# Flamingo-style block on eight cores: first operands in two loads, last queries projected inside the first maxima pass, values ahead of three keys' groups

## The chip, the cores and the metric

One Trainium2 chip, all 8 cores. Each core takes 2 of the 16 batches and runs the same program on them, without talking to the others. The metric is the device time of the slowest core in microseconds, for one execution.

## The reference

```
x = x + tanh(g_xattn) * xattn(layernorm(x), ctx_2048)
x = x + tanh(g_ffn)   * ffn(layernorm(x))

xattn:  q = concat(ctx, xn) @ Wq            # 32 heads of 8, per batch 128 x 256
        k, ssm_k = xn @ Wk, ctx @ Wsk       # 8 key heads, each shared by 4 query heads
        v, ssm_v = xn @ Wv, ctx @ Wsv
        scores = q k^T / sqrt(8) + alibi    # over both kinds of keys
        windows: 64 positions back (ctx keys), 32 back (own keys)
        o = softmax(scores) @ v ; o @ Wo
ffn:    q = x @ Wq ; 4 heads, two halves of 64
        top 8 of 128 keys for each half, top 8 of the 64 sums
        hidden = silu(x . e_down[i]) * relu(score) ; out = hidden @ e_up[i]
```

Everything is float32. `x` is (16, 128, 256), `ctx_2048` the same, and there are 2048 experts.

## The kernel before

The program is written per engine, with explicit semaphores; the order of the calls in each engine's part is the order of its instructions.

SP issues all loads, each with its own semaphore: `x_all`, then `first_sb` (the context of both batches, the context's half of `Wq`, the two key weights, a few constants and the identity), and after the wait for `x` the loads of `second_sb` (the rest of `Wq`, the value weights, the gates), `cb` (bfloat16 constants: masks, positions, slopes, an identity, rows for `m_cols`) and `wo_sb`; then the weights of the FFN one after another, each behind the landing of the one before.

TensorE first runs `keep_warm(16)`: 16 matmuls on a constant, whose result is not used. Then come the projections. A "group" `s` is batch `s // 2`, half of the heads `s % 2`: `ctx_project_q` and `ctx_project_k` do the context's part of the queries and keys of both batches, `project_q(s)` and `project_k(s)` add the part from `xn` for one group, `project_v(0)` does the values of batch 0. VectorE turns each projected query group into `q_own` (`spread_q`), ScalarE copies keys into `k_rep` (`k_copy`) and values into `v_near` and `v_far` (`v_copy`).

Attention is done in two passes of a group. `max_scores(s)` computes scores with queries on the partitions, for the row maxima only: first constants (mask and slopes, 8 matmuls of 512 columns), then 24 score matmuls. VectorE reduces them (`maxima(s)`, L494 to L505) and splits the result into bfloat16 columns `m_cols`; `turn_max(s)` transposes these on TensorE, VectorE copies them to `m_rows` (L509), and `scores(s)` computes the scores again with keys on the partitions, maxima subtracted. ScalarE takes the exponential, `times_v(s)` multiplies by the values.

PSUM is 8 banks in two tensors of 4. `b0_ps` holds the projections of queries, keys and values of the first stage and then the score tile of group 1, so that `max_scores(1)` may not begin before all queries, keys and the values of batch 0 have been copied out: it waits for `k_ready`, `q_ready` of all four groups and `v_ready`. `b1_ps` holds the transposes of `xn`, the warm-up's output and the score tile of group 0. `project_q(s)` and `project_k(s)` of batch 1 wait for the copy of the same half's group of batch 0, since they use the same bank.

The FFN (`query`, `sub_keys`, `hidden`, `coefficients`, `up_project`) follows; the change does not touch it.

Of the kernel before, what the change touches and what calls it, by code (L numbers as in the profile page):

```python
# [68 lines left out]
F_WK = F_WQ + KC * HID  # L69
F_SMALL = F_WK + 2 * KC * NKV * D  # L70
F_ALL = F_SMALL + C_ALL
# [9 lines left out]
B_MASK2 = B_SLOPE + NC * NJ * QB  # L81
# [3 lines left out]
B_ALL = B_ROWS + NC * 128  # L85


def program(nc, x, first, second, wo, fwq, keys_t, down_t, up, c_bf, c_iota, out):
    st = ExitStack()
    with st:  # L90
# [6 lines left out]
        def sem(name):  # L97
            return st.enter_context(nc.semaphore(name))
# [4 lines left out]
        first_sb = sb("first_sb", [128, F_ALL])  # L103
# [98 lines left out]
        up_ps = [b0_ps[:, 3, :], b0_ps[:, 0, :]]  # L202

        x_loaded = sem("x_loaded")
        first_loaded = sem("first_loaded")
        second_loaded = sem("second_loaded")
        cb_loaded = sem("cb_loaded")
        wo_loaded = sem("wo_loaded")
        iota_loaded = sem("iota_loaded")
        fwq_loaded = sem("fwq_loaded")  # L210
# [75 lines left out]
        @block.sync  # L286
        def _(sp):
            def load(dst, src, s):
                sp.dma_start(dst, src).then_inc(s, 16)

            load(x_all[:, :, :], x[:, :, :], x_loaded)
            load(first_sb[:, :], first[:, :], first_loaded)

            sp.wait_ge(x_loaded, 16)
            load(second_sb[:, :], second[:, :], second_loaded)
            load(cb[:, :], c_bf[:, :], cb_loaded)
            load(wo_sb[:, :, :], wo[:, :, :], wo_loaded)

            sp.wait_ge(wo_loaded, 16)
            load(iotas[:, :], c_iota[:, :], iota_loaded)  # L300
            load(keys_sb[:, :, :], keys_t[:, :, :], keys_loaded)
            sp.wait_ge(keys_loaded, 16)
            for k in range(KC):
                load(fwq_sb[:, k, :], fwq[128 * k:128 * k + 128, :], fwq_loaded)
                sp.wait_ge(fwq_loaded, 16 * (k + 1))
            for i in range(PARTS):
                es = slice(E // PARTS * i, E // PARTS * (i + 1))
                load(down_sb[:, :, es], down_t.rearrange("(k p) n -> p k n", p=128)[:, :, es], down_loaded)
                sp.wait_ge(down_loaded, 16 * (i + 1))
            for i in range(PARTS):  # L310
                a = slice(NI1 // PARTS * i, NI1 // PARTS * (i + 1))
                load(up_sb[:, a, :], up.rearrange("(a p) n -> p a n", p=128)[:, a], up_loaded)
                sp.wait_ge(up_loaded, 16 * (i + 1))
            for b in range(B):
                sp.wait_ge(y_ready, b + 1)
                sp.dma_start(out[b, :, :], x_in[b][:, :]).then_inc(out_stored, 16)
            sp.wait_ge(out_stored, 16 * B)

        @block.gpsimd
        def _(pool):  # L320
# [12 lines left out]
            pool.wait_ge(v_filled, 1)  # L333
            pool.memset(v_near[0:KB, :, 0, :, :], 0.0).then_inc(v_set, 1)
            pool.wait_ge(cb_loaded, 16)
            for s in range(NS):
                rows = cb[:, B_ROWS + 128 * (s % NC):B_ROWS + 128 * (s % NC) + 128]
                pool.tensor_copy(m_cols[s][:, :], rows).then_inc(cols_set, 1)
            pool.wait_ge(k_far_set, 1)
            for b in range(B):  # L340
                pool.wait_ge(k_ready, NC * (b + 1))
                for i, n in enumerate(FAR):
                    pool.tensor_copy(k_far[:, b, :, i, QB * i:QB * i + QB], k_rep[:, b, :, FAR[n]:FAR[n] + QB]).then_inc(k_far_set, 1)
            norm(0, var2_ready, var_eps2, rstd2, rstd2_ready)
            norm(1, var2_ready, var_eps2, rstd2, rstd2_ready)

        @block.scalar
        def _(act):
# [4 lines left out]
            def k_copy(s):  # L353
                b, c = divmod(s, NC)
                act.wait_ge(k_projected, s + 1)
                nc.scalar.copy(k_rep[:, b, c, KB:], k_ps[c][:, 256 * b:256 * b + 256]).then_inc(k_ready, 1)  # L356

            def v_copy(b):
                act.wait_ge(v_projected, b + 1)
                if b == 0:  # L360
                    act.wait_ge(v_set, 3)
                v = v_ps[b].rearrange("p (w h d) -> p w h d", w=NBLK, d=D)
                nc.scalar.copy(v_near[:, b, 1:NBLK, :, 0:D], v[:, 1:NBLK])
                nc.scalar.copy(v_near[KB:128, b, 0, :, 0:D], v[KB:128, 0])
# [47 lines left out]
            xn_copy(0)  # L412
            xn_copy(1)
            k_copy(0)
            k_copy(1)
            v_copy(0)
            k_copy(2)
            k_copy(3)
            act.wait_ge(second_loaded, 16)
# [25 lines left out]
        def _(dve):  # L445
# [219 lines left out]
            spread_q(0)  # L665
            spread_q(1)
            spread_q(2)
            maxima(0)
            spread_q(3)
            max_copy(0)  # L670
            maxima(1)
            max_copy(1)
# [36 lines left out]
        def _(pe):  # L709
# [4 lines left out]
                return nc.tensor.matmul(out, lhs, rhs, start=start, stop=stop, skip_group_check=True)  # L714

            def ctx_project_q():
                pe.wait_ge(first_loaded, 16)
                for c in range(NC):
                    for k in range(KC):
                        mm(q_ps[c], wq_sb[0][:, k, 128 * c:128 * c + 128], ctx_sb[:, :, k, :], start=(k == 0), stop=False)  # L720
# [65 lines left out]
            def max_scores(s, pieces=range(len(PIECES))):  # L786
                b, c = divmod(s, NC)
                rows = [slice(32 * g, 32 * g + 32) for g in range(NG4)]
                if 0 in pieces:
                    max_constants(s)  # L790
                for n, at, width, to in [PIECES[i] for i in pieces]:
                    for g, r in enumerate(rows):
                        last = mm(score_ps[s][:, g, to:to + width], q_own[r, b, c, n].rearrange("p j q -> p (j q)"), k_rep[r, b, c, at:at + width],
                                  start=False, stop=True)
                if len(PIECES) - 1 in pieces:
                    last.then_inc(max_filled, 1)

            def max_constants(s):
                b, c = divmod(s, NC)
                if s == 0:  # L800
                    pe.wait_ge(cb_loaded, 16)
                    pe.wait_ge(k_ready, 1)
                    pe.wait_ge(q_ready, 1)
                    pe.wait_ge(xn_t_ready, B)
                elif s == 1:

                    pe.wait_ge(k_ready, NS)
                    pe.wait_ge(q_ready, NS)
                    pe.wait_ge(v_ready, 1)
                else:  # L810
                    pe.wait_ge(exp_done, 2 if s == 2 else 6)
                rows = [slice(32 * g, 32 * g + 32) for g in range(NG4)]
                for g, r in enumerate(rows):
                    mm(score_ps[s][:, g, :], cb[r, B_EYE:B_EYE + 128], cb[r, B_MASK1:B_MASK1 + 512], start=True, stop=False)
                for g, r in enumerate(rows):
                    mm(score_ps[s][:, g, :], cb[r, B_SLOPE + 128 * c:B_SLOPE + 128 * c + 128], cb[r, B_KPOS1:B_KPOS1 + 512], start=False, stop=False)

            def turn_max(s):
                pe.wait_ge(max_split, s + 1)
                nc.tensor.transpose(score_ps[s][:, 0, 0:64].bitcast(BF16), m_cols[s][:, :], cb[:, B_IDENT:B_IDENT + 128]).then_inc(max_turned, 1)  # L820

            def scores(s, parts=range(2)):
# [156 lines left out]
                if NI1 - 1 in groups:  # L979
                    last.then_inc(up_done, 1)  # L980

            keep_warm(16)
            ctx_project_q()
            transpose_xn(0)
            transpose_xn(1)
# [2 lines left out]
            project_k(0)  # L988
            project_q(1)
            project_q(2)  # L990
            max_scores(0)
            project_q(3)
            project_k(1)
            project_v(0)
            project_k(2)
            project_k(3)
            turn_max(0)
            max_scores(1)
            scores(0)
            turn_max(1)  # L1000
            scores(1)
            max_scores(2)
            times_v(0)
            times_v(1)
# [5 lines left out]
            scores(2, (1,))  # L1010
            project_o(0)
            project_v(1)
            max_scores(3, range(3))
            transpose_xn2(0)
            max_scores(3, range(3, 6))
# [144 lines left out]
```

## Time and profile before

| | |
|---|---|
| three runs, us | 96.38, 97.49, 96.92 (median 96.92) |
| the profiled execution, us | 96.58 |
| its span on the slowest core (core 1), us | 94.7 |
| spans of the 8 cores, us | 93.7 to 94.7 |
| TensorE busy (matmul / weight load) | 91% / 76% |
| VectorE, ScalarE, GpSimd busy | 63%, 29%, 7% |
| loads | 7.63 MB in 28% of the 16 engines' time |

The span runs from the first to the last instruction of a core; the execution's own time holds some 2 us more around it. Busy shares are means over stages that differ: TensorE is busy nearly throughout, but in the first 8 us with the warm-up, and it waits in the attention stage for other engines. Times in the rows below are microseconds from the start of the span.

### The profile page before, as it was taken

The numbers are of one execution on the slowest core, as the hardware profiler recorded it, in microseconds if no ns is written. First come the engines' busy times: TensorE is split into PE (matmuls) and PEld (weight loads), VectorE is DVE, ScalarE is ACT, GpSimd is POOL, SyncE is SP. The second block draws the span as 40 slices with busy tenths as digits, with TensorE's granted clock in tenths as the row PEclk, the third lists the DMA queues.
The fourth block names the chain that finished last, engine by engine and source line by source line (L and its number), as shares of the span: only waits on it lengthen the run. The fifth ranks groups of instructions, "written<-read, shape, count | busy, mean of one in ns | idle before, by whom it ended". The sixth has DMA issues, their size and how long they took to land.

```text
span 94.7 us, 3503 instructions; the slowest of 8 cores (93.7 to 94.7 us)
## 1 busy us (share of the span) xinstructions
PE 85.8 (91%) x1564; PEld 72.3 (76%) x1564; DVE 59.6 (63%) x209; ACT 27.7 (29%) x51; POOL 6.9 (7%) x20
## 2 busy tenths in 40 slices
PE   6997999978599999898999989699999998999980
PEld 2326889867599787697998979498999986888860
DVE  4363065919308764286968696996999999952010
ACT  6200210521654208515486342434222200000000
POOL 7160120110000000200000000200000000000000
PEclk9999999999999999999999999999999999999999
DMA  0979442233321340333034303432320000001001
GB/s 22 257 208 299 186 80 90 95 116 111 118 94 29 106 112 10 118 111 102 16 111 111 94 23 111 111 107 50 97 86 10 0 0 0 7 7 55 0 0 55
DMA packets 5950, 7.84 MB, mean 83 GB/s; under 512 B 432, under 2 KB 4912, under 8 KB 5936
## 3 DMA queue, kind: packets, MB, share of 16 engines
q1 hardware_dynamic: 5936, 7.63, 28.0%
q8 instruction: 12, 0.20, 1.0%
q14 instruction: 2, 0.02, 0.1%
HBM read 7.36 MB, written 0.26 MB: 81 GB/s over the span
## 4 chain that ended last, share of the span: by engine, by line
PE 40%; DVE 24%; issue 22%; DMA 7%; ACT 3%; POOLq 1%; POOL 1%; SPq 0%
PE b_ps L714 21%; PE b_ps L978 10%; DMA first_sb<-first 7%; DVE m_neg L498 3%; DVE top_i L560 2%; PE b_ps L915 2%; DVE top_s L551 2%; DVE hs L647 1%; DVE m_neg L497 1%; DVE hs L642 1%; PE b_ps L929 1%; DVE probs L629 1%; PE b_ps L900 1%; DVE probs L282 1%; PE b_ps L885 1%
## 5 line engine op out<-in xcount | busy, mean ns | idle before, releaser
L947 PE MATMUL b_ps<-xn_t,down_sb 128*128 128x128 f32 x128 | 16.4, 279 | 0.0
L947 PEld LDWEIGHTS b_ps<-xn_t,down_sb 128*128 128x128 f32 x128 | 15.1, 192 | 0.6 <-issue 0.4
L978 PE MATMUL b_ps<-up_sb,hs 128*128 128x256 f32 x64 | 14.6, 383 | 0.0
L978 PEld LDWEIGHTS b_ps<-up_sb,hs 128*128 128x128 f32 x64 | 11.8, 190 | 1.8 <-issue 0.3
L374 ACT ACTIVATE probs<-b_ps 128x1024 f32<-128x1024 f32 x8 | 7.9, 1023 | 10.6 <-PE b_ps L714 10.6
L407 ACT ACTIVATE hs<-b_ps 128x512 f32<-128x512 f32 x8 | 4.8, 599 | 11.5 <-PE b_ps L947 11.5
L496 DVE TENSOR_REDUCE m_neg<-b_ps 128x4 f32<-128x256 f32 x4 | 1.7, 426 | 8.5 <-PE b_ps L714 8.5
L776 PE MATMUL b_ps<-const-bfloat16-1.0 128*128 128x512 bf16 x16 | 6.1, 564 | 0.8 <-PEq L1147 0.8
L714 PEld LDWEIGHTS b_ps<-k_rep,q_own 32*128 32x128 f32 x192 | 6.1, 186 | 0.7 <-issue 0.2
L714 PE MATMUL b_ps<-q_own,k_rep 32*128 32x128 f32 x128 | 5.5, 285 | 0.6 <-DVE m_rows L509 0.6
L714 PE MATMUL b_ps<-k_rep,q_own 32*128 32x128 f32 (+2 forms) x192 | 6.0, 265 | 0.0
L498 DVE TENSOR_REDUCE m_neg<-b_ps 128x8 f32<-128x1280 f32 x4 | 5.9, 1479 | 0.0
L776 PEld LDWEIGHTS b_ps<-const-bfloat16-1.0 128*128 128x128 bf16 x16 | 2.1, 134 | 4.3 <-issue 4.1
L328 POOL TENSOR_TENSOR rstd<-var_eps,half_neg 128x1 f32<-128x1 f32 x4 | 2.3, 578 | 40.6 <-DVE var_eps L462 40.5
L714 PEld LDWEIGHTS b_ps<-q_own,k_rep 32*128 32x128 f32 x128 | 4.3, 186 | 1.2 <-DVE m_rows L509 0.9
L490 DVE TENSOR_TENSOR q_own<-b_ps,first_sb 128x512 f32<-128x512 f32 x4 | 2.7, 688 | 4.0 <-PE b_ps L714 4.0
L653 DVE SCALAR_TENSOR_TENSOR x_all<-b_ps,second_sb,x_all 128x256 f32<-128x256 f32 x2 | 1.0, 478 | 6.3 <-PE b_ps L978 6.3
L714 PE MATMUL b_ps<-cb 32*128 32x512 bf16 (+2 forms) x64 | 4.0, 323 | 0.6 <-ACT k_rep L356 0.6
L915 PE MATMUL b_ps<-xn_t,fwq_sb 128*128 128x128 f32 x32 | 4.1, 281 | 0.5 <-ACT xn_t L391 0.5
L714 PE MATMUL b_ps<-probs,v_near 128*32 128x128 f32 x128 | 4.3, 275 | 0.0
L915 PEld LDWEIGHTS b_ps<-xn_t,fwq_sb 128*128 128x128 f32 x32 | 3.7, 191 | 0.7 <-ACT xn_t L391 0.7
L560 DVE FIND_INDEX8 top_i<-top_s,sims 128x8 uint32<-128x128 f32 x16 | 4.3, 283 | 0.0
(109 smaller groups left out, 140.0 us busy)
## 6 DMA issues: line engine op xcount, KB each, us to landing
down_sb<-down_t SPq DMA_DIRECT2D x8, 256.0 KB, 3.2
up_sb<-up SPq DMA_DIRECT2D x8, 256.0 KB, 2.8
first_sb<-first SPq DMA_DIRECT2D x1, 710.0 KB, 6.6
cb<-c_bf SPq DMA_DIRECT2D x1, 640.0 KB, 7.3
fwq_sb<-fwq SPq DMA_DIRECT2D x2, 256.0 KB, 2.7
second_sb<-second SPq DMA_DIRECT2D x1, 385.0 KB, 5.4
x_all<-x SPq DMA_DIRECT2D x1, 256.0 KB, 3.0
wo_sb<-wo SPq DMA_DIRECT2D x1, 256.0 KB, 7.4
```

Source lines behind the costliest of these rows:

```text
L328: pool.tensor_tensor(rstd[b][:, :], var_eps[b][:, :], half_neg[:, :], ALU.pow).then_inc(rstd_sem, 1)
L374: nc.scalar.activation(probs[b][:, kv:kv + 2, :], score_ps[s][:, 2 * pair:2 * pair + 2, :], ACT.Exp).then_inc(exp_done, 1)
L407: nc.scalar.activation(hs[b][:, 4 * c:4 * c + 4, :].rearrange("p a t -> p (a t)"), h_ps[c], ACT.Silu).then_inc(hs_ready, 1)
L490: v.tensor_tensor(q_own[:, b, c], q.unsqueeze(2).broadcast_to([128, NBLK, NJ, QB]), own_rows.unsqueeze(1).unsqueeze(3).broadcast_to([128, ...
L498: link(v.tensor_reduce(m_neg[s][:, :, 2:4], src[:, :, 192:512].rearrange("p g (n k) -> p g n k", n=2), AX_X, ALU.max, negate=True))
L551: best[half].append(mark(v.max(top_s[b][:, half, h], sims[b][:, half, h])))
L560: last = v.max_index(top_i[:, half, h], top_s[b][:, half, h], sims[b][:, half, h])
L714: return nc.tensor.matmul(out, lhs, rhs, start=start, stop=stop, skip_group_check=True)
L776: nc.tensor.matmul(to, one.broadcast_to([128, 128]), one.broadcast_to([128, 512]), start=True, stop=True)
L915: last = nc.tensor.matmul(fq_ps[b][h // 2][:, h % 2 * T:(h % 2 + 1) * T], fwq_sb[:, k, h * 128:(h + 1) * 128], xn2_t[b][:, k, :], start=(k ...
L947: last = nc.tensor.matmul(h_ps[c][:, i * T:(i + 1) * T], down_sb[:, k, a * NK:(a + 1) * NK], xn2_t[b][:, k, :], start=(k == 0), stop=(k == ...
L978: last = nc.tensor.matmul(up_ps[b][:, 0:HID], hs[b][:, a, :], up_sb[:, a, :], start=(a == 0), stop=(a == NI1 - 1))
```

## The change

SP loads `first_sb` in two pieces with a semaphore each (`ctx_loaded` for the columns up to `F_WK`, which are the context and the context's half of `Wq`; `first_loaded` for the rest), and `cb` in two pieces (`cb_loaded[0]` up to `B_MASK2`, `cb_loaded[1]` for the rest). `ctx_project_q` waits for the first piece of `first_sb` only. The constants of the maxima passes wait for the first piece of `cb`; GpSimd's `m_cols` copies and `turn_max(0)` wait for the second. The warm-up has 14 matmuls, not 16. `max_constants(s)` is called on its own, ahead of `max_scores(s)`.

```
 load(x_all[:, :, :], x[:, :, :], x_loaded)
-load(first_sb[:, :], first[:, :], first_loaded)
+load(first_sb[:, 0:F_WK], first[:, 0:F_WK], ctx_loaded)
+load(first_sb[:, F_WK:F_ALL], first[:, F_WK:F_ALL], first_loaded)

 sp.wait_ge(x_loaded, 16)
 load(second_sb[:, :], second[:, :], second_loaded)
-load(cb[:, :], c_bf[:, :], cb_loaded)
+load(cb[:, 0:B_MASK2], c_bf[:, 0:B_MASK2], cb_loaded[0])
+load(cb[:, B_MASK2:B_ALL], c_bf[:, B_MASK2:B_ALL], cb_loaded[1])
...
 # GpSimd, ahead of the m_cols copies
-pool.wait_ge(cb_loaded, 16)
+pool.wait_ge(cb_loaded[1], 16)
...
 # ScalarE
 k_copy(0)
+v_copy(0)
 k_copy(1)
-v_copy(0)
 k_copy(2)
...
 # VectorE
 spread_q(2)
+spread_q(3)
 maxima(0)
-spread_q(3)
 max_copy(0)
...
 def ctx_project_q():
-    pe.wait_ge(first_loaded, 16)
+    pe.wait_ge(ctx_loaded, 16)
...
 def max_scores(s, pieces=range(len(PIECES))):
-    if 0 in pieces:
-        max_constants(s)
...
 def max_constants(s):
     if s == 0:
-        pe.wait_ge(cb_loaded, 16)
+        pe.wait_ge(cb_loaded[0], 16)
...
 def turn_max(s):
     pe.wait_ge(max_split, s + 1)
+    if s == 0:
+        pe.wait_ge(cb_loaded[1], 16)
...
 # TensorE
-keep_warm(16)
+keep_warm(14)
...
 project_q(2)
+max_constants(0)
+project_q(3)
 max_scores(0)
-project_q(3)
+project_v(0)
 project_k(1)
-project_v(0)
 project_k(2)
 project_k(3)
+max_constants(1)
 turn_max(0)
 max_scores(1)
 scores(0)
 turn_max(1)
 scores(1)
+max_constants(2)
 max_scores(2)
...
+max_constants(3)
 max_scores(3, range(3))
```

On TensorE, around the first maxima pass, the order before was as follows. The rows that read `xn_t,second_sb` are query projections, `xn_t,wk_rep` a keys' group, `cb` the constants, `k_rep,q_own` the score matmuls, and `second_sb,first_sb` opens the values.

```order
L714 MATMUL b_ps<-xn_t,second_sb 128x128 [waits q_ready,xn_t_ready]
L714 MATMUL b_ps<-xn_t,second_sb 128x128
L714 MATMUL b_ps<-cb 128x512 [waits q_ready,xn_t_ready,k_ready,cb_loaded]
L714 MATMUL b_ps<-cb 128x512 x7
L714 MATMUL b_ps<-k_rep,q_own 128x64 x4
L714 MATMUL b_ps<-k_rep,q_own 128x128 x8
L714 MATMUL b_ps<-k_rep,q_own 128x32 x4
L714 MATMUL b_ps<-k_rep,q_own 128x128 x4
L714 MATMUL b_ps<-xn_t,second_sb 128x128 [waits q_ready,xn_t_ready]
L714 MATMUL b_ps<-xn_t,second_sb 128x128
L714 MATMUL b_ps<-xn_t,wk_rep 128x4x32 [waits xn_t_ready]
L714 MATMUL b_ps<-second_sb,first_sb 32x64 [waits q_ready,second_loaded]
```

The same place in the changed kernel:

```order
L717 MATMUL b_ps<-xn_t,second_sb 128x128 [waits q_ready,xn_t_ready]
L717 MATMUL b_ps<-xn_t,second_sb 128x128
L717 MATMUL b_ps<-cb 128x512 [waits q_ready,xn_t_ready,k_ready,cb_loaded0]
L717 MATMUL b_ps<-cb 128x512 x7
L717 MATMUL b_ps<-xn_t,second_sb 128x128 [waits q_ready,xn_t_ready]
L717 MATMUL b_ps<-xn_t,second_sb 128x128
L717 MATMUL b_ps<-k_rep,q_own 128x64 x4
L717 MATMUL b_ps<-k_rep,q_own 128x128 x8
L717 MATMUL b_ps<-k_rep,q_own 128x32 x4
L717 MATMUL b_ps<-k_rep,q_own 128x128 x4
L717 MATMUL b_ps<-second_sb,first_sb 32x64 [waits q_ready,second_loaded]
```

The last query projection now stands between the constants and the score matmuls, and the values follow these directly; the keys' group that stood ahead of the values stands behind them.

On TensorE, from the last two keys' groups to the second maxima pass, before:

```order
L714 MATMUL b_ps<-xn_t,wk_rep 128x4x32 [waits k_ready,xn_t_ready]
L714 MATMUL b_ps<-xn_t,wk_rep 128x4x32
L820 MATMUL b_ps<-cb,m_cols 128x128 [waits max_split]
L714 MATMUL b_ps<-cb 128x512 [waits v_ready,q_ready,k_ready]
L714 MATMUL b_ps<-cb 128x512 x7
L714 MATMUL b_ps<-k_rep,q_own 128x64 x4
```

And in the changed kernel:

```order
L717 MATMUL b_ps<-xn_t,wk_rep 128x4x32 [waits k_ready,xn_t_ready]
L717 MATMUL b_ps<-xn_t,wk_rep 128x4x32
L717 MATMUL b_ps<-cb 128x512 [waits v_ready,q_ready,k_ready]
L717 MATMUL b_ps<-cb 128x512 x7
L823 MATMUL b_ps<-cb,m_cols 128x128 [waits cb_loaded1,max_split]
L717 MATMUL b_ps<-k_rep,q_own 128x64 x4
```

The transpose of the first maxima (L820, now L823) has moved behind the constants of the second pass.

On ScalarE, the copies out of the projections, before:

```order
L356 COPY k_rep<-b0_ps 128x256 [waits k_projected] x2
L363 COPY v_near<-b0_ps 128x24x8 [waits v_set,v_projected]
L364 COPY v_near<-b0_ps 64x8x8
L366 COPY v_far<-b0_ps 32x8x8 x2
L356 COPY k_rep<-b0_ps 128x256 [waits k_projected] x2
```

And in the changed kernel:

```order
L359 COPY k_rep<-b0_ps 128x256 [waits k_projected]
L366 COPY v_near<-b0_ps 128x24x8 [waits v_set,v_projected]
L367 COPY v_near<-b0_ps 64x8x8
L369 COPY v_far<-b0_ps 32x8x8 x2
L359 COPY k_rep<-b0_ps 128x256 [waits k_projected] x3
```

One copy of keys moved from ahead of the values' four copies to behind them.

## Rows read from the trace of the kernel before

**Rows 1.** Spans of the cores and their mean granted clock.
```profile
core 1: 94.7 us, clock 0.999
...
core 7: 94.6 us, clock 1.000
```

**Rows 2.** Chain that ended last, core 1: start, length (us), what.
```profile
1.17 6.55 DMA first_sb<-first
...
17.88 0.32 ACT v_near L363
...
18.86 0.66 ACT k_rep L356 x2
...
19.57 1.92 PE b_ps L714 x56
```

**Rows 3.** Timeline of core 1: start, length, engine, line, what [idle before].
```profile
0.77 6.12 PE L776 MATMUL b_ps<-const-bfloat16-1.0 128*128 128x512 bf16 x16 [0.77 <-PEq L1147]
...
3.75 0.43 DVE L460 BATCH_NORM_STATS2 stats<-x_all 128x6 f32<-128x256 f32 x1 [1.54 <-DMA x_all<-x]
...
4.56 2.33 PE L776 MATMUL b_ps<-const-bfloat16-1.0 128*128 128x512 bf16 x7
...
7.76 1.99 PE L714 MATMUL b_ps<-first_sb 128*128 128x256 f32 x8 [0.87 <-DMA first_sb<-first]
...
11.43 1.00 POOL L338 COPY m_cols<-cb 128x128 bf16<-128x128 bf16 x4 [5.00 <-DMA cb<-c_bf]
...
11.76 0.61 PE L714 MATMUL b_ps<-xn_t,second_sb 128*128 128x128 f32 x4
...
12.40 0.69 DVE L490 TENSOR_TENSOR q_own<-b_ps,first_sb 128x512 f32<-128x512 f32 x1 [3.76 <-PE b_ps L714]
...
13.86 0.61 PE L714 MATMUL b_ps<-cb 32*128 32x512 bf16 x8
14.30 1.43 PE L714 MATMUL b_ps<-k_rep,q_own 32*128 32x64 f32 x48
...
15.65 0.71 PE L714 MATMUL b_ps<-xn_t,second_sb 128*128 128x128 f32 x4
...
15.80 0.42 DVE L496 TENSOR_REDUCE m_neg<-b_ps 128x4 f32<-128x256 f32 x1 [1.15 <-PE b_ps L714]
...
16.74 0.24 PE L714 MATMUL b_ps<-second_sb,first_sb 128*32 128x64 f32 x1
...
18.46 0.17 DVE L505 TENSOR_TENSOR m_cols<-m_neg,m_cols 128x16 bf16<-128x16 f32 x1
...
74.45 4.91 PE L978 MATMUL b_ps<-up_sb,hs 128*128 128x256 f32 x22
```

**Rows 4.** Loads, core 1: SP's issues of `up_sb`; one load's issue to landing.
```profile
46.62 21.07 SPq L289 DMA_DIRECT2D up_sb<-up  x8
...
second_sb<-second SPq DMA_DIRECT2D x1, 385.0 KB, 5.4
```

**Rows 5.** Stretches of core 1: engines' busy times, clock, DMA share, last number GB/s.
```profile
0.00:5.60 5.60, 4.83 (x12) 1.75 (x13) 2.77 (x10) 2.33 (x2) 3.03 (x9) 1.00 0.59 135
0.00:6.50 6.50, 5.73 (x15) 2.07 (x16) 3.41 (x11) 2.33 (x2) 3.85 (x10) 1.00 0.66 158
```

**Rows 6.** Core 7: the same stretches, and its timeline of TensorE.
```profile
0.00:5.60 5.60, 4.83 (x12) 1.75 (x13) 2.35 (x9) 2.33 (x2) 2.73 (x8) 1.00 0.63 137
...
0.00:6.60 6.60, 5.83 (x16) 2.08 (x16) 3.09 (x11) 2.33 (x2) 3.62 (x10) 1.00 0.68 154
...
7.20 1.99 PE L714 MATMUL b_ps<-first_sb 128*128 128x256 f32 x8 [0.28 <-DMA first_sb<-first]
```

**Rows 7.** Timeline of core 5, warm-up: matmuls (PE) and weight loads (PEld).
```profile
4.57 2.62 PE L776 MATMUL b_ps<-const-bfloat16-1.0 128*128 128x512 bf16 x7
...
6.27 0.15 PEld L776 LDWEIGHTS b_ps<-const-bfloat16-1.0 128*128 128x128 bf16 x1 [0.28 <-issue]
6.59 0.10 PEld L776 LDWEIGHTS b_ps<-const-bfloat16-1.0 128*128 128x128 bf16 x1 [0.17 <-issue]
```

More of the change, by code:

```diff
@@ L204, in program @@
         x_loaded = sem("x_loaded")
+        ctx_loaded = sem("ctx_loaded")
         first_loaded = sem("first_loaded")
         second_loaded = sem("second_loaded")
-        cb_loaded = sem("cb_loaded")
+        cb_loaded = [sem("cb_loaded0"), sem("cb_loaded1")]
         wo_loaded = sem("wo_loaded")
@@ L291, in _ @@
             load(x_all[:, :, :], x[:, :, :], x_loaded)
-            load(first_sb[:, :], first[:, :], first_loaded)
+            load(first_sb[:, 0:F_WK], first[:, 0:F_WK], ctx_loaded)
+            load(first_sb[:, F_WK:F_ALL], first[:, F_WK:F_ALL], first_loaded)
             sp.wait_ge(x_loaded, 16)
             load(second_sb[:, :], second[:, :], second_loaded)
-            load(cb[:, :], c_bf[:, :], cb_loaded)
+            load(cb[:, 0:B_MASK2], c_bf[:, 0:B_MASK2], cb_loaded[0])
+            load(cb[:, B_MASK2:B_ALL], c_bf[:, B_MASK2:B_ALL], cb_loaded[1])
             load(wo_sb[:, :, :], wo[:, :, :], wo_loaded)
@@ L334, in _ @@
             pool.memset(v_near[0:KB, :, 0, :, :], 0.0).then_inc(v_set, 1)
-            pool.wait_ge(cb_loaded, 16)
+            pool.wait_ge(cb_loaded[1], 16)
             for s in range(NS):
@@ L414, in _ @@
             k_copy(0)
+            v_copy(0)
             k_copy(1)
-            v_copy(0)
             k_copy(2)
@@ L667, in _ @@
             spread_q(2)
+            spread_q(3)
             maxima(0)
-            spread_q(3)
             max_copy(0)
@@ L716, in ctx_project_q @@
             def ctx_project_q():
-                pe.wait_ge(first_loaded, 16)
+                pe.wait_ge(ctx_loaded, 16)
                 for c in range(NC):
@@ L788, in max_scores @@
                 rows = [slice(32 * g, 32 * g + 32) for g in range(NG4)]
-                if 0 in pieces:
-                    max_constants(s)
                 for n, at, width, to in [PIECES[i] for i in pieces]:
@@ L800, in max_constants @@
                 if s == 0:
-                    pe.wait_ge(cb_loaded, 16)
+                    pe.wait_ge(cb_loaded[0], 16)
                     pe.wait_ge(k_ready, 1)
@@ L819, in turn_max @@
                 pe.wait_ge(max_split, s + 1)
+                if s == 0:
+                    pe.wait_ge(cb_loaded[1], 16)
                 nc.tensor.transpose(score_ps[s][:, 0, 0:64].bitcast(BF16), m_cols[s][:, :], cb[:, B_IDENT:B_IDENT + 128]).then_inc(max_turned, 1)
@@ L980, in up_project @@
                     last.then_inc(up_done, 1)
-            keep_warm(16)
+            keep_warm(14)
             ctx_project_q()
@@ L990, in _ @@
             project_q(2)
+            max_constants(0)
+            project_q(3)
             max_scores(0)
-            project_q(3)
+            project_v(0)
             project_k(1)
-            project_v(0)
             project_k(2)
             project_k(3)
+            max_constants(1)
             turn_max(0)
@@ L1001, in _ @@
             scores(1)
+            max_constants(2)
             max_scores(2)
@@ L1012, in _ @@
             project_v(1)
+            max_constants(3)
             max_scores(3, range(3))
```

## The prediction

> **What bounds the kernel now.** I read the cores first: core 1 is the slowest, core 7 is 0.1 us behind it [rows 1]. Then the chain of waits of core 1. It starts with the load of `first_sb`, issued at 1.17 us and landed 6.55 us later; TensorE projects until the values are done; ScalarE copies the values from 17.88 and the last two keys' groups from 18.86 to 19.52; TensorE makes the second maxima pass from 19.57 to 21.49, and VectorE waits for it [rows 2]. So three things set this stage: when the first operands land, how much TensorE work stands ahead of the first reduction, and the chain "values projected, values copied, last keys copied". Before 7.76 TensorE only keeps warm, until 6.89, and then waits 0.87 us for `first_sb` [rows 3].
>
> Does a gain here reach the end? From that reduction on the order of all engines is the same in both kernels, and every link of the chain is another engine. The only other clock is SP's stream of weights: its last `up_sb` load is issued by 67.69 [rows 4], and TensorE opens that projection at 74.45 [rows 3]. With 6.8 us for one 256 KB load, a gain or loss at 21.49 should reach the end one for one.
>
> **Term 1, the first load split.** `first` is 128 x 1420 floats (0.727 MB) a core; its first 1024 columns are 0.524 MB and hold all that `ctx_project_q` reads. With `x` (0.262 MB) ahead, the bytes that must be in before TensorE can start fall from 0.989 to 0.786 MB. Core 1 had moved 135 x 5.6 = 0.756 MB at 5.6 us and 158 x 6.5 = 1.027 MB at 6.5 [rows 5]; so 0.786 is passed near 5.75 and 0.989 near 6.35. A landing trails its bytes: `first_sb` landed at 7.72, so 1.37 behind in core 1. Core 7 moved 137 x 5.6 = 0.767 MB by 5.6 and 154 x 6.6 = 1.016 MB by 6.6, passed 0.786 near 5.7 and 0.989 near 6.5, and started on `first_sb` at 7.20, 0.7 behind [rows 6]. These two lags are my bounds. Core 1's new piece lands between 5.75 + 0.7 = 6.45 and 5.75 + 1.37 = 7.1; I take the middle, 6.8, so TensorE starts 7.76 - 6.8 = 0.96 earlier. Core 7's lands between 6.4 and 7.1; near its own lag, 6.6, so 0.6 earlier. A floor stands under this: the warm-up. Two matmuls fewer take 0.4 us off at the upper clock and 0.85 at the lower, so core 1's end at 6.89 moves to about 6.45, and core 5's, at 7.19 [rows 7], to between 6.35 and 6.8.
>
> The Trainium skill, "DMA: Bandwidth & Descriptors", section "Anatomy of one DMA — SWDGE (gpsimd) path", fits a DMA by a fixed 2.0 us plus its bytes at 436 GB/s. That is for another issue path than SP's, but as an estimate 0.203 MB fewer would save 0.47 us, and the whole change 0.2. The rows of this trace move 135 to 158 GB/s up to here, with all eight cores loading; they give more.
>
> The second piece has cover. The transposes want its identity 1.83 us after the context's queries start, at 8.4 to 8.6, against 7.7 if it lands when the whole did. Should the extra load cost 0.4 us, it is still in time. `second_sb` is issued when `x` is in, 3.75 [rows 3], landed 5.4 later [rows 4], at 9.15, and is wanted at 11.76 - 0.96 = 10.8. The whole `cb` was in at 11.43, and the first constants at 13.86 [rows 3] go to 12.9: splitting `cb` frees nothing that is waited for. The two extra issues on SP fall ahead of its wait for `x` and into a full queue; `wo_sb`, 0.4 later at most, is needed late. All of this at nothing; if the identity were 1 us late, 0.1 to 0.3 of the gain would go.
>
> **Term 2, the last queries inside the first pass.** Before, constants at 13.86, scores at 14.30 for 1.35, then `project_q(3)` at 15.65 for 0.55; VectorE starts to reduce at 15.80, 1.50 after the first score matmul [rows 3]. After, `project_q(3)` stands between constants and scores: scores start at 14.85 - S, where S is term 1's gain, and the reduction at 16.35 - S, 15.39 in core 1. The spread of those queries (0.69 us [rows 3]) falls into the 1.15 us that VectorE idles ahead of the reduction. The reduction's last write of columns ends 2.83 after its start (15.80 to 18.63 [rows 3]): 19.18 - S.
>
> **Term 3, values ahead of three keys' groups.** After, scores end and values start at 16.20 - S. Before, they started at 16.74 [rows 3]; their copies began 1.14 later (17.88) and took 0.98 [rows 2]. So the copies end at 18.32 - S. But `k_copy(1)` is now queued behind them on ScalarE, and `project_k(3)` waits for it, as both use one bank: one copy 0.33 (half of 0.66 [rows 2]), 18.65 - S; 0.05 to TensorE; a projection and its hand-over 0.64 (11.76 to 12.40 [rows 3]), 19.34 - S; the last copy 0.33 and 0.05 more: the second pass begins at 19.72 - S, where it was 19.57. **A new wait, 0.15 us net**, is the price: a copy and a projection, formerly hidden under the values, stand in the chain, and eat what the values' earlier start gives.
>
> In that pass `turn_max(0)` now stands between constants and scores. It takes some 0.10 of TensorE; its columns are ready at 19.18 - S, ahead of its turn at 20.16 - S, so it doesn't stall, and who waits for it, `scores(0)`, comes after the pass anyway. Sum: gain S - 0.15 - 0.10 = S - 0.25. Core 1: 0.96 - 0.25 = 0.71, span 94.0. Core 7: 0.60 - 0.25 = 0.35, span 94.25. The slowest core decides: 94.7 falls to 94.2, **gain 0.5 us**.
>
> **Against the times.** The profiled execution took 96.58 us with its span of 94.7, so it would be 96.1 after. The other three runs of before are 96.38, 96.92 (their median) and 97.49; all four average 96.84, 0.26 above the profiled one. For such runs I predict 96.84 - 0.5 = **96.3 us**.
>
> **Rivals.**
> - *The context lands late.* For it: the landing trails the bytes by up to 1.37 us, which may be the queue's slowest engine and no matter of size. Against: 0.2 MB fewer are ahead of it. With S near 0.4 the gain is 0.15: 96.7. The page's fit above would land here. Chance 0.18.
> - *More is gained.* All cores start at the warm-up's end, 6.4 to 6.45, and the copies of term 3 are through sooner, so that its 0.25 vanishes: core 1 gains 1.3, core 7 0.8, the slowest between them: 95.5 to 96.0. For it: 6.45 is core 1's early bound. Against: it needs both. Chance 0.18.
> - *TensorE's clock: slower than before.* The warm-up has two matmuls fewer and the first real work comes up to 1 us earlier. Nine of the sixteen, of 512 columns each, start in the 3.79 us from 0.77 to 4.56: 0.42 us each, so 1.2 GHz; the last seven take 2.33 us in core 1 and 2.62 in core 5 [rows 3, 7], so the rise to 2.4 GHz falls among them. Should it come only after `ctx_project_q`, those 1.83 us double: 96.3 + 1.8 = 98.1. From 0.5 us of work at 1.2 GHz the gain is gone, from 1.5 us it is slower by 1%. Against: even in core 5 the last warm-up load stands 0.32 behind the one before, at 6.59 [rows 7], so the rise was near 6.5, about when the new work begins; and 0.87 us of idle in core 1 did not bring the clock down. Chance 0.07. The Trainium skill, "TensorE: Matmul & The Clock Gate", Part 1, has idleness throttle the clock and busy time release it, at a moment that varies from run to run; by cores 1 and 5 the trace agrees.
>
> **How the numbers follow.** The forecast, a gain of 0.2 to 0.8 (96.0 to 96.6), has 0.57. The range 95.4 to 97.1 takes in the first two rivals and 0.3 to 0.4 for the scatter of runs; the clock stays out. 1% of 96.92 is 0.97 us, about what a measurement can tell from no change. Faster by more: the second rival, 0.18, and the forecast's edge, 0.03, so 0.21. Slower: 0.08, the clock and some scatter. Within 1%: 0.71.
>
> **What would show it.** Right: `ctx_project_q` starts at 6.4 to 7.0 in all cores; core 1's first reduction at 15.4; the second pass still waits for ScalarE's last `k_rep` copy, with TensorE idle on both sides of `project_k(3)`; VectorE's second reduction near 20.8. Wrong: the start at 7.3 or later; matmuls of `ctx_project_q` at half speed; a wait for the identity at the first transpose, or for `cb`; or idle time of VectorE after the second reduction that the old trace doesn't have, which would say that the gain did not carry.

## The result, and the profile after

| | before | changed kernel |
|---|---|---|
| median of 42 runs each, us | 97.13 | 97.63 |
| ratio to before, with its 95% interval | | 1.0053 [1.0037, 1.0069] |
| the profiled execution, us | 96.58 | 98.05 |
| span of its slowest core, us | 94.7 (core 1) | 96.2 (core 3) |
| spans of the 8 cores, us | 93.7 to 94.7 | 94.2 to 96.2 |
| start of `ctx_project_q`, mean of 8 cores | 7.15 (6.89 to 7.76) | 6.51 (5.93 to 7.32) |
| span less that start, mean of 8 cores | 87.06 | 88.37 |

The medians are of all runs; the ratios, here and below, leave out executions that were over 1.5% above the fastest of the same kernel or in which one half of the chip ran slower at a lower clock.

The kernel became slower by 0.5 us (0.4 to 0.7), where I had forecast 0.5 us faster; 97.63 also lies above my range. The change is within the 1% that I took for no change, but its interval leaves out zero, and the sign is the wrong one. The table's last two rows already split it: TensorE starts earlier, as intended, and needs longer from there to the end.

The spans of the cores after ([rows 1] before):

```profile
core 1: 94.2 us, clock 1.000
...
core 3: 96.2 us, clock 1.000
...
core 7: 95.3 us, clock 1.000
```

The chain of waits of core 3, the slowest, answers to [rows 2] (start, length, what):

```profile
1.17 6.11 DMA first_sb<-first
7.32 2.00 PE b_ps L717 x8
...
17.20 0.32 ACT v_near L366
18.19 0.38 ACT k_rep L359
18.71 0.70 PE b_ps L717 x4
19.43 0.38 ACT k_rep L359
19.86 0.61 PE b_ps L717 x8
20.47 0.16 PE b_ps L823
20.63 1.51 PE b_ps L717 x48
22.17 0.43 DVE m_neg L499
```

Its timeline answers to [rows 3] (start, length, engine, line, what, the idle time before and what ended it):

```profile
0.77 4.93 PE L779 MATMUL b_ps<-const-bfloat16-1.0 128*128 128x512 bf16 x14 [0.77 <-PEq L1154]
...
7.32 2.00 PE L717 MATMUL b_ps<-first_sb 128*128 128x256 f32 x8 [1.62 <-DMA first_sb<-first]
...
13.41 0.61 PE L717 MATMUL b_ps<-cb 32*128 32x512 bf16 x8
...
13.96 0.52 PEld L717 LDWEIGHTS b_ps<-xn_t,second_sb 128*128 128x128 f32 x4 [0.42 <-issue]
13.96 0.71 PE L717 MATMUL b_ps<-xn_t,second_sb 128*128 128x128 f32 x4
...
14.60 1.54 PE L717 MATMUL b_ps<-k_rep,q_own 32*128 32x64 f32 x48
...
16.20 0.43 DVE L499 TENSOR_REDUCE m_neg<-b_ps 128x4 f32<-128x256 f32 x1 [0.81 <-PE b_ps L717]
...
18.71 0.68 PE L717 MATMUL b_ps<-xn_t,wk_rep 128*128 128x128 f32 x4 [0.46 <-ACT k_rep L359]
...
19.86 0.61 PE L717 MATMUL b_ps<-cb 32*128 32x512 bf16 x8 [0.46 <-ACT k_rep L359]
...
29.43 0.42 DVE L499 TENSOR_REDUCE m_neg<-b_ps 128x4 f32<-128x256 f32 x1 [3.87 <-PE b_ps L717]
```

The start of a core is set by when its load lands (in a few cores by the end of the warm-up), and that scatters between cores and executions. What the order costs is therefore best read from `ctx_project_q`'s start on. Four points serve below: VectorE's first reduction, TensorE's constants of the second pass, the second reduction, the third reduction. In core 1 before, which started at 7.76, they stand at 15.80, 19.57, 21.51 and 28.77, so 8.04, 11.81, 13.75 and 21.01 after the start. In core 3 after they stand at 16.20, 19.86, 22.17 and 29.43 with a start at 7.32: 8.88, 12.54, 14.85 and 22.11. Seven of the 8 cores before give the same numbers within 0.05 and the eighth within 0.11; the 8 cores after agree within 0.03. So the new order costs 0.84 up to the first reduction and 1.10 up to the second, and nothing is added between the second and the third (7.26 in both). Against it stands a mean start 0.64 earlier: 1.10 - 0.64 = 0.46, near the measured half microsecond. The starts are those of one execution of each kernel, though, and the experiments below show how much they scatter, so that some of this agreement is luck.

### The profile page after: what moved, and what is told of

It is laid out like the page before. It is cut to its first block, busy times and chain, and to the rows that moved or that the text cites. A ratio compares the mean times of both kernels' runs of the same rounds, so it can differ in the third digit from the quotient of the medians.

```text
span 96.2 us, 3502 instructions; the slowest of 8 cores (94.2 to 96.2 us)
## 1 busy us (share of the span) xinstructions
PE 85.6 (89%) x1562; PEld 72.1 (75%) x1562; DVE 59.8 (62%) x209; ACT 27.7 (29%) x51; POOL 6.9 (7%) x20
## 4 chain that ended last, share of the span: by engine, by line
PE 55%; issue 23%; DVE 8%; DMA 6%; ACT 2%; POOLq 1%; POOL 1%; SPq 0%
PE b_ps L717 25%; PE b_ps L981 15%; PE b_ps L950 8%; DMA first_sb<-first 6%; DVE m_neg L501 3%; PE b_ps L918 2%; DVE m_neg L500 1%; PE b_ps L932 1%; PE b_ps L903 1%; PE b_ps L888 1%; DVE m_neg L499 1%; ACT k_rep L359 1%; POOLq L90 1%; PE b_ps L894 1%; PE b_ps L823 1%
## 5 line engine op out<-in xcount | busy, mean ns | idle before, releaser
L779 PE MATMUL b_ps<-const-bfloat16-1.0 128*128 128x512 bf16 x14 | 4.9, 528 | 0.8 <-PEq L1154 0.8
```

Source lines behind the costliest of these rows:

```text
L779: nc.tensor.matmul(to, one.broadcast_to([128, 128]), one.broadcast_to([128, 512]), start=True, stop=True)
```

## The experiments

My theory after this result: the split load gives its 0.6 us, and the order takes 1.1 us back, through three moves that are each dearer than I had summed. Rivals: the loads give nothing and the earlier starts are chance; one move costs it all; the loads' split itself disturbs later loads. Each kernel is told by its distance from before. Where a kernel moves or parts something around the maxima passes, `max_constants(s)` is a call of its own as in the changed kernel, and stands directly ahead of `max_scores(s)` unless the diff shows otherwise, which changes no order. Points are given from the start of `ctx_project_q`; a core that ran `ctx_project_q` at the lower clock is left out of them.

**`e_loads`: the loads alone.** The old order, with `first_sb` in two pieces and 14 warm-up matmuls.

```
-load(first_sb[:, :], first[:, :], first_loaded)
+load(first_sb[:, 0:F_WK], first[:, 0:F_WK], ctx_loaded)
+load(first_sb[:, F_WK:F_ALL], first[:, F_WK:F_ALL], first_loaded)
...
-    pe.wait_ge(first_loaded, 16)
+    pe.wait_ge(ctx_loaded, 16)
...
-keep_warm(16)
+keep_warm(14)
```

> The kernel before with the first load in two pieces and 14 warm-up matmuls, all orders as before. Theory (the new order is what costs; the split itself pays): the context's queries start 0.6 us earlier on the mean of the cores, as in the changed kernel (6.51 against 7.15), and from there to the second reduction it is the old 13.75 us, so about 0.6 us faster, 96.5. Rival (the split costs as much elsewhere, by the second piece or the clock): no change or slower, with a wait at the first transposes or slow matmuls in the context's queries.

Measured: 96.56 us, ratio 0.9933 [0.9907, 0.9959], 0.65 us faster (0.4 to 0.9). Mean start 6.74, so 0.41 earlier than before in the profiled executions, less than the 0.64 of the changed kernel with the same loads; the points are 8.04, 11.80, 13.75 and 21.01, those of before. Between the cores the start varies widely, as cores 7 and 5 show:

```profile
5.82 1.99 PE L716 MATMUL b_ps<-first_sb 128*128 128x256 f32 x8
```

```profile
7.36 1.99 PE L716 MATMUL b_ps<-first_sb 128*128 128x256 f32 x8 [1.64 <-DMA first_sb<-first]
```

Core 7 had its operands at the end of the warm-up and waited for nothing; core 5 waited 1.64 us. The split pays. What the shorter warm-up adds to it is asked further down.

**`e_order`: the order alone.** All moves of calls on TensorE, ScalarE and VectorE as in the diff; one load each, 16 warm-up matmuls.

> The changed kernel with one load each for first and cb and 16 warm-up matmuls: the new orders alone. Theory (the new order costs 1.1 us): start as before, near 7.15, start to second reduction 14.85 us instead of 13.75, total 1.1 us slower, 98.2. Rival (order costs the 0.25 that the prediction gave it, and the rest is the loads): start to second reduction 14.0.

Measured: 98.18 us, ratio 1.0106 [1.0070, 1.0143], 1.0 us slower. The points are 8.88, 12.53, 14.84 and 22.10, those of the changed kernel, though its `cb` comes in one load. The two parts add up: -0.65 + 1.03 = +0.4, against +0.5 for the whole.

**`e_q3`: only the last queries inside the first pass.**

```
 project_q(2)
-max_scores(0)
+max_constants(0)
 project_q(3)
+max_scores(0)
 project_k(1)
...
 # VectorE
+spread_q(3)
 maxima(0)
-spread_q(3)
```

> The kernel before with only project_q(3) between the constants and the scores of the first pass, and its spread ahead of the first reduction. Theory (each change between matmuls that use 32 rows of the array and matmuls that use all 128 costs some 0.15 to 0.2 us): from the start to the first reduction 8.9 us instead of 8.04, of which only 0.44 is the projection; to the second constants about +0.3. Rival (plain time of the projection only): first reduction at 8.5, second constants unchanged.

Measured: 98.36 us, ratio 1.0111 [1.0062, 1.0161], on 4 runs only. The points are 8.88, 12.21, 14.16 and 21.42: +0.84 at the first reduction, +0.41 at the second. TensorE and VectorE in core 0:

```profile
13.31 0.61 PE L714 MATMUL b_ps<-cb 32*128 32x512 bf16 x8
...
13.86 0.71 PE L714 MATMUL b_ps<-xn_t,second_sb 128*128 128x128 f32 x4
...
14.50 1.54 PE L714 MATMUL b_ps<-k_rep,q_own 32*128 32x64 f32 x48
...
15.97 0.71 PE L714 MATMUL b_ps<-xn_t,wk_rep 128*128 128x128 f32 x4
16.11 0.43 DVE L496 TENSOR_REDUCE m_neg<-b_ps 128x4 f32<-128x256 f32 x1 [0.81 <-PE b_ps L714]
```

Before, scores followed constants by 0.44, and the reduction followed the first score by 1.50 [rows 3]. Here it is 1.19 and 1.61: four matmuls that took 0.55 at their old place, behind the scores, cost 0.75 between two kinds that use 32 rows (`32*128`) and 0.10 more in the scores behind them. In a run of their own form four such matmuls take 0.44 (11.22 to 11.66 in this core), and 0.44 is also what comes back up to the second constants (12.21 - 8.88 = 3.33, before 3.77). So what stays, 0.41, is the price of the place: 0.31 around the projection and 0.10 in the scores. The points explain 0.4 us of the slowdown; the rest, over half, is outside the stage. In four cores of this profile TensorE stood 0.28 to 0.77 us at `times_v(0)`, waiting for nothing that the profile shows. With 4 runs I don't lean on the ratio of this kernel, only on its points.

**`e_turn`: only `turn_max(0)` behind the second constants.**

```
 project_k(3)
+max_constants(1)
 turn_max(0)
 max_scores(1)
```

> The kernel before with only turn_max(0) moved behind the constants of the second pass. Theory (two changes of row mode for one transpose): second constants to second reduction 2.31 us instead of 1.94, so 0.37 slower in all. Rival (prediction's price): 0.10. Third possibility: it waits for its columns; then VectorE's split ends after the constants begin.

Measured: 97.58 us, ratio 1.0042 [1.0014, 1.0071]. Points 8.04, 11.81, 14.12 and 21.38: from the constants to the reduction 2.31 instead of 1.94. One matmul of 128 columns costs 0.37 us there:

```profile
18.83 0.61 PE L714 MATMUL b_ps<-cb 32*128 32x512 bf16 x8 [0.65 <-ACT k_rep L356]
19.37 0.23 PE L818 MATMUL b_ps<-cb,m_cols 128*128 128x128 bf16 x1
19.53 1.54 PE L714 MATMUL b_ps<-k_rep,q_own 32*128 32x64 f32 x48
```

**`e_values`: only the values ahead of the second keys' group**, on TensorE and ScalarE.

```
 project_q(3)
-project_k(1)
 project_v(0)
+project_k(1)
...
 # ScalarE
 k_copy(0)
-k_copy(1)
 v_copy(0)
+k_copy(1)
```

> The kernel before with only the values ahead of the second keys' group on TensorE and ahead of its copy on ScalarE. What is left of the changed kernel's 1.10 us when the queries (0.41) and the transpose (0.37) are taken off is 0.32: theory (one copy and one projection stand in the chain behind the values, more than their earlier start gives back): start to second constants 12.1 instead of 11.80, start to second reduction 14.07, 0.3 us slower. The prediction's own working gives 0.15 less the part that the queries' move gives, and the rival (values earlier is a gain by itself) 11.5 or less.

Measured: 97.80 us, ratio 1.0076 [1.0043, 1.0110]. Points 8.04, 12.32, 14.27 and 21.53: the second pass starts 0.51 later. I had expected 0.3 and missed by 0.2. ScalarE, then TensorE, in core 1, where `ctx_project_q` starts at 6.43:

```profile
16.10 0.32 ACT L363 COPY v_near<-b_ps 128x192 f32<-128x192 f32 x1 [4.21 <-PE b_ps L714]
...
17.09 0.65 ACT L356 COPY k_rep<-b_ps 128x256 f32<-128x256 f32 x2
...
17.60 0.68 PE L714 MATMUL b_ps<-xn_t,wk_rep 128*128 128x128 f32 x4 [0.47 <-ACT k_rep L356]
...
18.32 0.37 ACT L356 COPY k_rep<-b_ps 128x256 f32<-128x256 f32 x1 [0.59 <-PE b_ps L714]
...
18.75 0.61 PE L714 MATMUL b_ps<-cb 32*128 32x512 bf16 x8 [0.41 <-ACT k_rep L356]
```

The values' copies began 10.12 after the start of `ctx_project_q` before (17.88 - 7.76, [rows 2, 3]) and begin 9.67 after it here: 0.45 gained. Then copy, projection, copy stand one behind the other with both engines idle in turn: from 17.09 to 18.75, 1.66, where the two copies at the end took 0.71 before (18.86 to 19.57). 1.66 - 0.71 - 0.45 = 0.50.

My 0.3 was what the other two moves leave of 1.10, and they don't add up that way: alone the three cost 0.41, 0.37 and 0.52 at the second reduction, 1.30 together, and in the changed kernel 1.10. The 0.2 lie in the keys' group that the values pass. Here it stands in a run of its own form, and passing it brings the values' copies 0.45 forward. Where the queries have left the place behind the scores, it follows these directly and takes 0.64 (15.97 to 16.61 in core 0 of `e_q3`), and passing it brings them 0.64 forward (10.52 after the start in `e_q3`, 9.88 in the changed kernel).

**`e_full` and `e_rows`: why does one small matmul cost 0.37?** The old order, with work whose result is unused put between the constants and the scores of the second pass: one matmul over all 128 rows, or three over 32 rows each, as the constants and scores are, all of 128 columns.

```
 # e_full
+nc.tensor.matmul(b1_ps[:, 3, 0:128], cb[:, B_IDENT:B_IDENT + 128],
+                 cb[:, B_IDENT:B_IDENT + 128], start=True, stop=True)
 # e_rows
+for g in range(1, NG4):
+    r = slice(32 * g, 32 * g + 32)
+    mm(b1_ps[:, g, 384:512], cb[r, B_EYE:B_EYE + 128],
+       cb[r, B_MASK2:B_MASK2 + 128], start=True, stop=True)
```

> The kernel before plus one matmul between the constants and the scores of the second pass, whose result is not used: 128 rows by 128 columns, bfloat16, like turn_max(0) but waiting for nothing. Theory (the change between 32-row and 128-row matmuls costs, not the transpose's wait or its data): constants to second reduction 2.31 us instead of 1.94. Rival (what costs in turn_max is its wait or its input): 2.0 to 2.05.

> The same place, but three matmuls of 32 rows each by 128 columns, in three row groups, result not used. More instructions and the same columns, and no change of row mode. Theory: constants to second reduction 2.0 us (1.94 plus 0.06 of columns). Rival (any extra instruction there costs): 2.2 or more.

Measured: `e_full` 97.73 us, ratio 1.0076 [1.0049, 1.0103], second reduction at 14.12, so +0.37, exactly as `turn_max(0)` there. `e_rows` 97.34 us, ratio 1.0029 [0.9999, 1.0059], 13.85, so +0.10. The times themselves moved by more, 0.7 and 0.3 us; what is beyond the points is not explained here, and I go by the points. The two in core 1 of each, with the weight loads (`PEld`):

```profile
19.00 0.61 PE L714 MATMUL b_ps<-cb 32*128 32x512 bf16 x8 [0.59 <-ACT k_rep L356]
19.54 0.10 PEld L981 LDWEIGHTS b_ps<-cb 128*128 128x128 bf16 x1 [0.42 <-issue]
19.54 0.23 PE L981 MATMUL b_ps<-cb 128*128 128x128 bf16 x1
19.70 1.54 PE L714 MATMUL b_ps<-k_rep,q_own 32*128 32x64 f32 x48
```

```profile
19.03 0.61 PE L714 MATMUL b_ps<-cb 32*128 32x512 bf16 x8 [0.59 <-ACT k_rep L356]
19.26 0.10 PEld L714 LDWEIGHTS b_ps<-cb 32*128 32x128 bf16 x3
19.47 0.22 PE L714 MATMUL b_ps<-cb 32*128 32x128 bf16 x3
```

The three start 0.44 behind the first constant, as scores do; the single full one starts 0.54 behind it, and the scores 0.16 behind that. No wait for data differs: `e_full`'s matmul reads only `cb`, as the constants do. What costs is going from 32 rows to 128 and back: 0.37 - 0.10 = 0.27 us more for one matmul than for three that stay in the form. The weight loads show where it goes. In `e_rows` they start 0.21 ahead of their matmuls, under the constants; in `e_full` the weight load starts with its matmul, 0.54 behind the first constant. It isn't that full-size weight loads never run ahead: between two groups of 128-row matmuls one starts 0.11 ahead of its matmul (11.65 and 11.76 in core 3 after). The two runs don't price the way out and the way back apart.

The Trainium skill, "TensorEngine Tiling (Array Packing)", section "Tiling Modes", under "Key Properties", says that changing the tiling mode, as against moving to another tile of the same mode, drains TensorE. The traces agree: 0.42 us of idle time put down to "issue" stand in front of the first full-size weight load behind the constants, in `e_full` as in the rows of core 3 above.

**`e_q3first`: a place with fewer switches.** The split load and 14 warm-up matmuls, and `project_q(3)` directly behind `project_q(2)`, ahead of the constants, so that the pass is whole.

```
 project_q(2)
+project_q(3)
+max_constants(0)
 max_scores(0)
-project_q(3)
```

> Two loads, 14 warm-up matmuls, and project_q(3) ahead of the first constants, right behind project_q(2), with its spread ahead of the first reduction; all else as before. The queries stand in one run of 128-row matmuls, so no change of mode is added. Theory: the second constants come 11.8 to 11.9 after the start and the second reduction 13.8 to 13.9, against 14.16 with the queries between constants and scores; total equal to two loads alone (96.6) within 0.1. Rival (moving the last queries costs wherever they go): 14.1 and 0.4 us slower than two loads alone.

Measured: 97.05 us, ratio 0.9990 [0.9966, 1.0014]. Points 8.94, 12.25, 14.20 and 21.46: my 13.8 to 13.9 missed, the rival's 14.1 was near. Core 1:

```profile
12.52 0.68 PE L716 MATMUL b_ps<-xn_t,second_sb 128*128 128x128 f32 x4 [0.21 <-DVE q_own L492]
13.13 0.61 PE L716 MATMUL b_ps<-cb 32*128 32x512 bf16 x8
```

`project_q(3)` shares its bank with `project_q(1)` and now waits 0.21 us until VectorE has spread that one, and the whole first pass stands behind that wait. Without any switch inside the pass it comes out no better than `e_q3`, but for another reason. Against `e_loads` the constants start 0.90 later (6.99 after the start instead of 6.09). Of that 0.45 is plain work and comes back behind the scores; the other 0.45 is the wait and the restart after it. So this run does not test the switch of form by itself; it shows that this place has a price of its own. Against the two loads alone it is 0.5 us slower (ratios 0.9990 and 0.9933), as its rival said.

**`e_after_turn`: the changed kernel with `turn_max(0)` put back** ahead of `max_constants(1)`.

```
-max_constants(1)
 turn_max(0)
+max_constants(1)
 max_scores(1)
```

> The changed kernel with turn_max(0) back ahead of the second constants; everything else changed. Theory (its place costs 0.37 us by two changes of row mode): constants to second reduction 1.94, start to second reduction 14.5 instead of 14.85, 97.25 instead of 97.63. Rival (the pieces of the order are not additive, the transposed maxima would now hold up the constants): 14.85 as before, since the transpose waits for VectorE's columns.

Measured: 97.28 us, ratio 1.0004 [0.9974, 1.0033]. Points 8.88, 12.53, 14.47: 0.38 less than the changed kernel at the second reduction. That is the 0.37 of `e_turn`, now inside the whole change, and the time agrees with what I expected. The two other moves still eat the loads' gain.

**`e_loads12` and `e_loads16`: how long a warm-up?** `e_loads` with 12 and with all 16 matmuls.

```
-keep_warm(14)
+keep_warm(12)
```

> Two loads with 12 warm-up matmuls, orders as before. Theory (the landing sets the start in most cores, the warm-up in a few): in the run with 14, three of eight cores started with no idle time after the warm-up, at 5.8 to 6.4, and the late ones (7.0 to 7.6) waited 0.45 to 1.6 us for the load; the slowest core is a late one, so 96.5, as with 14, within 0.15. Rival (the warm-up is the bound): 0.2 to 0.4 faster than with 14. Rival (the clock): in cores whose rise comes late the context's queries run at 1.2 GHz and start to first reduction is over 8.04 by up to 1.

> Two loads with all 16 warm-up matmuls. Theory: the split alone, and not the shorter warm-up, brings most of the gain: the early cores start at 6.5 to 7.0, the late ones where they did, 7.0 to 7.6; 96.6 to 96.8. Rival (the warm-up is what gave the gain): as before, 97.1.

Measured: with 16, 96.53 us, ratio 0.9944 [0.9914, 0.9975], mean start 6.93, points as before. With 12, the median of all 13 runs is 97.83, and only 3 of them count in the ratio, 0.9919 [0.9868, 0.9970]: the rival of the clock came true. In cores 6 and 7 of its profiled execution `ctx_project_q` ran at the lower clock, which leaves a core's mean granted clock at 0.98. The same 0.98 stands in one to three cores of 8 more of the 13 runs (in a tenth, four cores stand at 0.93 to 0.95). Core 6:

```profile
0.77 4.42 PE L778 MATMUL b_ps<-const-bfloat16-1.0 128*128 128x512 bf16 x12 [0.77 <-PEq L1149]
...
7.26 3.52 PE L716 MATMUL b_ps<-first_sb 128*128 128x256 f32 x8 [2.08 <-DMA first_sb<-first]
```

Stretches of that core (the numbers behind the engines' busy times are the granted clock, the DMA engines' share and GB/s):

```profile
4.00:6.00 2.00, 1.19 (x5) 0.31 (x3) 1.85 (x7) 0.00 (x0) 0.90 (x2) 1.00 0.89 234
8.00:10.00 2.00, 2.00 (x6) 1.62 (x5) 0.71 (x4) 0.00 (x0) 0.00 (x0) 0.50 0.97 311
```

The same eight matmuls take 3.52 us instead of 1.99, at a granted clock of 0.50, so 1.2 GHz, after 2.08 us of idle time; both cores' first reduction came 1.5 to 1.7 later. A mean clock of 0.98 in single cores also stands in runs with 14 matmuls: in 2 of the 42 of the changed kernel, 2 of the 13 of `e_after_turn` and 2 of the 12 of `e_q3first`, though in none of the 12 of `e_loads`. With 16 it stands in one of the 11 of `e_turn` and in none of the 12 of `e_loads16`. The three ratios of the split load, with 12, 14 and 16, can't be told apart, so no gain from a shorter warm-up is shown, and a risk is. **The split load with the full warm-up beats both kernels.**

## Why the prediction was wrong, point by point

The step that failed is the price of the new orders, the 0.25 in "gain S - 0.25". The mechanism that I gave for it, a new serial piece and one more matmul in the chain, is there, but the traces and `e_order` show 1.10 us. Three terms were too small, by about 0.3 each: term 2, the serial piece of term 3, and `turn_max(0)`.

**Term 1, the first load split: right in kind, roughly right in size.** I took 0.96 for core 1 and 0.60 for core 7. The mean start moved 0.64 earlier (7.15 to 6.51), the latest core's 0.44 (7.76 to 7.32), and the part alone made the kernel 0.65 us faster, between 0.4 and 0.9. (The estimate by the Trainium skill's "DMA: Bandwidth & Descriptors" was 0.47 for these bytes; that interval holds it too.) The starts, 5.93 to 7.32, are wider than my 6.4 to 7.0, and core 3's piece landed at 7.28, outside both of my bounds. The bounds were weaker than they looked: the bytes that I counted at 5.6 and 6.5 us hold those of other transfers too (`second_sb` is issued at 3.75), since the 1.027 MB at 6.5 are more than `x` and `first` together, and `first` landed only at 7.72. Which core is late is chance: core 1, slowest before, started at 6.18 after, and core 3, fastest before, was the slowest. So that 0.6 came out near is partly luck. The rival "the context lands late", with S near 0.4, can't be excluded by starts of single executions; it too forecast a gain. Not all cores started at the warm-up's end, as the rival "more is gained" had it: seven of eight waited for the load.

**What I put at nothing did cost nothing.** No transpose waited for the identity and no constant for `cb`; `e_order`, with `cb` in one load, has the changed kernel's points, so its split neither gave nor took anything. (One of SP's two extra issues, that of `cb`, stands behind the wait for `x` and not ahead of it as I wrote; `wo_sb` was issued at 4.8 to 5.6 instead of 4.3 to 5.2, and was read only past 35.)

**A gain here reaches the end: right, for losses too.** The third reduction follows the second by 7.26 in every kernel, and span less start is 1.31 longer after than before, of which 1.10 stands at the second reduction. Of the last 0.2, see below.

**Term 2, "scores start at 14.85 - S ... and the reduction at 16.35 - S": mis-sized.** This sets the first reduction 8.59 after the start; measured 8.88. I priced `project_q(3)` at the 0.55 that it took at its old place, followed by matmuls of its own form. Between constants and scores it takes 1.19 - 0.44 = 0.75, and the first score is followed by the reduction after 1.60 instead of 1.50. 0.20 + 0.10 makes the 0.3 that were missed. That price at its old place already held one change of form, from the scores, which the keys' group took over when the queries left (0.64 instead of 0.54).

**Term 3, "A new wait, 0.15 us net": the mechanism right, the size wrong.** The second pass waits for ScalarE's last `k_rep` copy with TensorE idle 0.46 us on both sides of `project_k(3)`, as said. But I put it 11.96 after the start (19.72 - 7.76); it was 12.54. Half of that is term 2's delay handed on (values' copies end at 10.87 instead of 10.56). The other half is the serial piece, for which I summed 0.33 + 0.05 + 0.64 + 0.33 + 0.05 = 1.40: the rows of core 3 show 0.38 from start to end of a single copy, where I took half of the length of two overlapping ones, 0.33; 0.14 until TensorE begins (18.57 to 18.71), not 0.05; 0.72 from the projection to the copy, not 0.64; 0.38 and 0.05 again. That is 1.67.

**Term 3, `turn_max(0)` "takes some 0.10 of TensorE": wrong by 0.27.** It takes 0.37, which is the switch to 128 rows and back, as `e_full` against `e_rows` shows. I had checked its data and who waits for it, and not the form of what it stands between. `e_after_turn` shows it in the whole kernel.

Together: I wrote "gain S - 0.25", and the order costs 1.10. The misses are 0.3 (term 2 up to the values' copies), 0.27 (the serial piece) and 0.27 (`turn_max(0)`), which make the 0.85 between them. The Trainium skill's rule on tiling modes, cited above, spoke against two of the three moves, and I did not weigh it.

**The rivals.** TensorE's clock, my only case on the slower side, was not the cause: the matmuls of `ctx_project_q` take 2.00 us in core 3 after 1.62 us of idle time, and 1.99 to 2.00 in the other seven. Shorter warm-ups do run into it, with 12 matmuls in most runs and with the changed kernel's 14 in a few. I had no rival in which the order's price exceeds the loads' gain, and that is what occurred. With 1.10 of cost for the order, any start less than 1.10 earlier makes the kernel slower.

**What stays open.** Core 3 after has a span less start of 88.88, 0.9 more than core 1's 88.02. It stood idle twice, in long runs of cheap matmuls, for nothing that the profile shows:

```profile
71.62 0.71 PE L717 MATMUL b_ps<-hots 64*128 64x32 bf16 x43 [0.65 <-issue]
```

```profile
84.72 0.67 PE L717 MATMUL b_ps<-probs 64*128 64x32 bf16 x41 [0.28 <-issue]
```

Such stalls, mostly 0.15 to 0.8 us (once 1.31), come in some cores of every kernel: in cores 0 and 7 before, in 3, 6 and 7 after. In these two places they always leave the same number of matmuls in the group but for what was added or removed ahead of it: in `hots` 45 before and with 16 warm-up matmuls, 43 with two fewer, 46 in `e_full` with one more, 48 in `e_rows` with three more. So they sit at a fixed count of TensorE instructions. That points to how instructions are supplied; it was not tried, and why a core has it in one execution and not in another is not known. The stalls add up to 0.59 us over the 8 cores before and 2.03 after, a difference of 0.18 a core, which is the last 0.2 us of the mean; core 3's two, 0.93 us, and the latest start of all made it the slowest.

## What to carry to other kernels

A matmul's price depends on what stands on both sides of it: before one is moved into a run of another tile form, count the switches of form, which cost 0.27 us for a pair around one matmul here, more than the matmul itself, and 0.41 around four. When a step is moved behind another one on the critical path, sum the serial chain from single instructions and hand-overs between engines, not from the overlapped means of a group, since in a chain nothing overlaps. Change loads and orders apart: here the split load alone was worth 0.5 to 0.65 us, and the orders that came with it 1.0 us against it.

## What the runs showed of the hardware

- Between matmuls on 32 rows, one on 128 rows and 128 columns cost 0.37 us, and three on 32 rows and as many columns 0.10 us together.
- After the warm-up, idle times of 1.62 us (core 3 after), 1.79 (core 0 of `e_turn`) and 2.06 (core 4 of `e_values`) left the clock at its upper level for the next eight matmuls (1.99 to 2.00 us). Idle times of 1.98 (core 2 of `e_after_turn`), 2.08 and 2.32 (cores 6 and 7 of `e_loads12`) and, with all 16 warm-up matmuls, 2.64 us (core 2 of `e_turn`) did not: 3.50 to 3.63 us. Since 2.06 kept it and 1.98 did not, the length of the idle time alone does not decide it; what else does was not tested. Core 4 of `e_values`, core 2 of `e_after_turn` and core 2 of `e_turn`, which had a span of 98.6:

```profile
8.05 2.00 PE L714 MATMUL b_ps<-first_sb 128*128 128x256 f32 x8 [2.06 <-DMA first_sb<-first]
...
7.82 3.63 PE L717 MATMUL b_ps<-first_sb 128*128 128x256 f32 x8 [1.98 <-DMA first_sb<-first]
...
9.72 3.63 PE L714 MATMUL b_ps<-first_sb 128*128 128x256 f32 x8 [2.64 <-DMA first_sb<-first]
```

- The same first load lets cores start between 5.82 and 7.59 within one execution of `e_loads`. This scatter is larger than the whole effect of the change, so points taken from each core's own start told more than its spans.
